# First attention's row loads: one transfer for a group's keys, four for its queries, all issued by SyncE

## The chip, the cores and the metric

The kernel runs on one core of one Trainium2 chip. The metric is the device time of one launch in microseconds (us), as the median of the runs; lower is better.

## What is computed

Two layers on 2048 rows of 128 numbers. The first layer's attention, with 16 heads of 8 numbers, is the part that the change touches:

```python
xn = _layernorm(x, axis=-1)
# s = _L0_attn_ref(xn, ...): kernel attention, all 2048 rows against all 2048 rows
qkv = (x @ w_qkv).reshape(Bx, Sx, H, 3 * HD)             # H = 16, HD = 8
q, k, v = jnp.split(qkv, 3, axis=-1)
scores = jnp.einsum('bhqd,bhkd->bhqk', q, k) / sqrt(HD)
w = jax.nn.relu(scores)
attn = w / (jnp.sum(w, axis=-1, keepdims=True) + KERN_EPS)
out = einsum(attn, v) @ w_out + b_out
y = x + out
s = layernorm(y) * gamma + beta
# g = silu(_L0_ffn_ref(xn, ...)): a routed block over 255 selected rows
x = x + s * g
# then the second layer: causal attention with 16 heads of 64, and a gated block
```

## The kernel before

The program is a row of blocks, each ended by a barrier of all engines: `prepare` (layer norm, projections), `routed0` (the routed block), `attention0` (the first attention), `between`, and the second attention. `prepare` splits the projected queries and keys into a high and a low part and stores them in device memory. Each of the four groups of four heads then wants two tiles of 128 partitions x 2048: for each head 32 partitions that hold every pairing of the query's two parts with the key's two parts, so that one matmul over 32 partitions gives the score. `load_rows` fills them; groups 0 and 1 are loaded from SyncE in `routed0`, group 3 from SyncE and group 2 from ScalarE's queue at the start of `attention0`. `attention0` makes 16 turns (four chunks of 512 queries, and in each the four groups in order), and every turn has 16 steps: TensorE's scores, ReLU on ScalarE and VectorE, TensorE's weighted sum. TensorE waits for a group's rows at the start of each of the first four turns, and ScalarE's ReLUs stand behind its own issues.

Of the kernel before, what the change touches and what calls it, by code (L numbers as in the profile page):

```python
# [16 lines left out]
S = 2048  # L17
# [5 lines left out]
H = 16  # L23
# [3 lines left out]
GH = 4  # L27
G = H // GH
VW = 32
LOADS = 2 * PARTS * GH  # L30
LN_EPS = 1e-5
KERN_EPS = 1e-6
RMS_EPS = 1e-6
# [42 lines left out]
def prepare(nc, a, sh):  # L76

    with ExitStack() as ctx:
# [49 lines left out]
        @block.sync  # L128
        def _(sp):
            for c in range(NC):  # L130
                sp.dma_start(sh.x[:, c * TC:(c + 1) * TC, :], x_view[:, c * TC:(c + 1) * TC, :])\
                    .then_inc(x_loaded[c], 16)
            sp.dma_start(wqkv[:, :], a["L0_attn_w_qkv"]).then_inc(w_loaded, 16)
            sp.dma_start(router_b[:, :], a["L0_ffn_router_w"].rearrange("d o -> (o d)").partition_broadcast(P))\
                .then_inc(router_loaded, 16)
            sp.dma_start(bias_b[:, :], a["L0_ffn_router_b"].partition_broadcast(P)).then_inc(router_loaded, 16)
            sp.dma_start(pos_own[:, :], pos_dram.rearrange("(t p) -> p t", p=P),
                         allow_slow_non_contiguous=True).then_inc(router_loaded, 16)
            sp.dma_start(pos_last[:, :], pos_dram[MP - 1:MP].partition_broadcast(P)).then_inc(router_loaded, 16)
            for m in range(2):  # L140
                for n in range(PARTS):

                    sp.wait_ge([high_done, low_done][n], NC * (m + 1))
                    sp.dma_start(sh.parts_dram[m, n], parts[:, m, n, :].bitcast(F32)).then_inc(parts_stored, 16)
            sp.wait_ge(parts_stored, 16 * 2 * PARTS)

        @block.gpsimd
# [92 lines left out]
def load_rows(queue, sh, group, q_rows, k_rows, loaded):  # L240

    for h in range(GH):
        head = slice((group * GH + h) * HD0, (group * GH + h + 1) * HD0)
        for n in range(PARTS):
            rows = slice(h * ROWS0 + n * PARTS * HD0, h * ROWS0 + (n + 1) * PARTS * HD0)
            queue.dma_start(q_rows[rows, :].bitcast(F32),
                         sh.parts_dram[0, n, head, :].unsqueeze(0).to_broadcast([PARTS, HD0, S]))\
                .then_inc(loaded, 16)
            queue.dma_start(k_rows[rows, :].bitcast(F32), sh.parts_dram[1, :, head, :]).then_inc(loaded, 16)


def join_moments(nc, sh, src, t0, tiles):
# [60 lines left out]
def attention0(nc, a, sh):  # L313

    with ExitStack() as ctx:
# [63 lines left out]
        @block.sync  # L379
        def _(sp):  # L380

            load_rows(sp, sh, 3, q_rows[3], k_rows[3], rows_loaded[3])
            sp.dma_start(sh.w_out[:, :], a["L0_attn_w_out"]).then_inc(sh.join_loaded, 16)
            for n, name in enumerate(("b_out", "gamma", "beta")):
                sp.dma_start(sh.rows[:, n, :], a["L0_attn_" + name].partition_broadcast(P)).then_inc(sh.join_loaded, 16)
            for n, name in enumerate(("w_gate", "w_up")):
                sp.dma_start(sh.w_int[:, n, :].rearrange("p (t d) -> p t d", d=D),
                             a["L1_ffn_" + name].rearrange("(t p) d -> p t d", p=P)).then_inc(sh.join_loaded, 16)
            sp.dma_start(sh.w_int[:, 2, :], a["L1_ffn_w_down"]).then_inc(sh.join_loaded, 16)
            load_heads_start(sp, a, sh)  # L390
# [107 lines left out]

        @block.scalar
        def _(act):  # L500
            load_rows(act, sh, 2, q_rows[2], k_rows[2], rows_loaded[2])

            def copy_out(turn):

                act.wait_ge(weighted, (turn + 1) * T)
                if turn:
                    act.wait_ge(out_turned, turn)
                nc.scalar.copy(sh.o_sb[:, :], out_bank[turn % 2]).then_inc(out_copied, 1)

            def copy_rows(c):  # L510
                act.wait_ge(o_turned, c + 1)
                if c:
                    act.wait_ge(projected, c)
                nc.scalar.copy(oT[:, :], out_bank[1]).then_inc(oT_done, 1)

            def deviation(c, n):
                at = slice(c * TC, (c + 1) * TC)
                act.wait_ge(var_done, 2 * c + n + 1)
                nc.scalar.activation(sh.root[:, n, at], sh.var_eps[:, n, at], ACT.Sqrt).then_inc(root_done, 1)

            for s in range(STEPS):
                turn, kt = divmod(s, T)
                if s >= WR:
                    act.wait_ge(weighted, s - WR + 1)
                for m in range(2):
                    n = 2 * s + m
                    act.wait_ge(scored, n + 1)
                    for i in range(2 if n in ON_ACT else 1):
                        nc.scalar.activation(w[:, s % WR, 2 * m + i, :], pair_bank[n % RING][i], ACT.Relu)\  # L529
                            .then_inc(act_relu, 1)  # L530
                if kt == LAG - 1 and turn:
                    copy_out(turn - 1)
                if s - COPY_O in JOIN:
                    copy_rows(JOIN[s - COPY_O])
                if s in AFTER and AFTER[s][1] == VARIANCE + 1:
                    deviation(AFTER[s][0], 0)
                if s in AFTER and AFTER[s][1] == VARIANCE_X + 1:
                    deviation(AFTER[s][0], 1)
# [1369 lines left out]
def build(nc, a, out):  # L1908
    with ExitStack() as ctx:
        sh = Shared()  # L1910

        def sb(name, shape, dt=F32):
            return ctx.enter_context(nc.sbuf_tensor(name, shape, dt))

        sh.x = sb("x", [P, T, D])
        sh.xa = sb("xa", [P, T, D + 2])
        sh.xnT = sb("xnT", [P, S])
        sh.g = sb("g", [P, T, D])
        sh.w_heads = sb("w_heads", [P, 3, H, HD1])

        sh.w_high, sh.w_low = (sb(name, [P, 2, H, HD1], F32R) for name in ("w_high", "w_low"))
        sh.x_high, sh.x_low = (sb(name, [P, S], F32R) for name in ("x_high", "x_low"))
        sh.wo = sb("wo", [P, H // 2, D])
        sh.row_o = sb("row_o", [P, D])
        sh.causal, sh.ident_b = (sb(name, [P, 2, P], BF16) for name in ("causal", "ident_b"))
        sh.ones_r = sb("ones_r", [P, P], F32R)
        sh.own_tile = sb("own_tile", [P, TC, P])
        sh.bias_rows = sb("bias_rows", [H // 2, 3 * P])
        sh.bias_loaded, sh.heads_loaded, sh.row_loaded, sh.wo_loaded = (
            ctx.enter_context(nc.semaphore(name))  # L1930
            for name in ("bias_loaded", "heads_loaded", "row_loaded", "wo_loaded"))
        sh.ident = sb("ident", [P, P])
        sh.ones = sb("ones", [P, P])
        sh.psum = ctx.enter_context(nc.psum_tensor("psum", [P, 8, C], F32))
        sh.bank = [sh.psum[:, b, :] for b in range(8)]
        sh.parts_dram = nc.dram_tensor("parts_dram", [2, PARTS, D, S], F32, kind="Internal").ap()
        with ExitStack() as layer0:
            def sb0(name, shape, dt=F32):
                return layer0.enter_context(nc.sbuf_tensor(name, shape, dt))

            sh.v0 = sb0("v0", [P, T, D])

            sh.v_cols = sb0("v_cols0", [P, T, GH, VW])
            sh.q_rows = [sh.x_high, sb0("q_rows1", [P, S], F32R)]
            sh.k_rows = [sh.x_low, sb0("k_rows1", [P, S], F32R)]
            sh.rows_loaded = [layer0.enter_context(nc.semaphore(f"rows_loaded{n}")) for n in range(2)]
            prepare(nc, a, sh)
            routed0(nc, a, sh)

            sh.o0 = sb0("o0", [P, 2, TC, G * GH * HD0])  # L1950
            sh.o_sb = sb0("o_sb", [P, C])
            sh.den = sb0("den", [P, TC, GH])
            sh.w_out = sb0("w_out", [P, D])
            sh.rows = sb0("rows", [P, 3, D])
            sh.w_int = sb0("w_int", [P, 3, F1], I32)
            sh.stats = sb0("stats_j", [P, T, 6])
            sh.moments = sb0("moments_j", [P, 2, T, 2])
            sh.var_eps, sh.root, sh.rstd, sh.shift = (
                sb0(name + "_j", [P, 2, T]) for name in ("var_eps", "root", "rstd", "shift"))
            sh.newton = sb0("newton_j", [P, T])  # L1960
            sh.join_loaded = layer0.enter_context(nc.semaphore("join_loaded"))
            attention0(nc, a, sh)
            between(nc, a, sh)
        attention1(nc, a, sh, out)
# [16 lines left out]
```

## Time and profile before

| | before |
|---|---|
| median of 3 runs | 1501.8 us |
| lowest to highest | 1497.62 to 1502.35 us |
| the profiled execution's own time | 1497.75 us |
| its span in the trace | 1495.9 us |
| PE busy | 1338.2 us (89%) |
| DVE busy | 1026.3 us (69%) |
| ACT busy | 730.9 us (49%) |
| POOL busy | 705.5 us (47%) |

PE is TensorE, PEld its weight loads, DVE VectorE, ACT ScalarE, POOL GpSimd, SP SyncE; a name with a q at its end (ACTq, SPq) is the engine's instruction stream when it issues a transfer. The profile is of one execution; its times are microseconds from the span's start. PEclk is the granted clock of TensorE as a share of full speed (2.4 GHz). The time in square brackets behind a row of a timeline is how long the engine was idle before it, and what ended that.

### The profile page before, as it was taken

The numbers are of one execution on the slowest core, as the hardware profiler recorded it, in microseconds if no ns is written. First come the engines' busy times: TensorE is split into PE (matmuls) and PEld (weight loads), VectorE is DVE, ScalarE is ACT, GpSimd is POOL, SyncE is SP. The second block draws the span as 40 slices with busy tenths as digits, with TensorE's granted clock in tenths as the row PEclk, the third lists the DMA queues.
The fourth block names the chain that finished last, engine by engine and source line by source line (L and its number), as shares of the span: only waits on it lengthen the run. The fifth ranks groups of instructions, "written<-read, shape, count | busy, mean of one in ns | idle before, by whom it ended". The sixth has DMA issues, their size and how long they took to land.

```text
span 1495.9 us, 25720 instructions
## 1 busy us (share of the span) xinstructions
PE 1338.2 (89%) x9954; PEld 701.7 (47%) x9954; DVE 1026.3 (69%) x1612; ACT 730.9 (49%) x1167; POOL 705.5 (47%) x521
## 2 busy tenths in 40 slices
PE   5398279999999999798999999999999999999895
PEld 3377212222222223655555555555656555555552
DVE  6875158888888887577676676676676666766762
ACT  2043057787777777443444444444434344444331
POOL 1100104201010010155878877867777678778686
PEclk9598679999999999999999999999999999999997
DMA  4210013000000000000000000000000000000000
GB/s 172 76 54 13 35 65 96 2 1 2 2 2 1 2 1 2 1 1 1 1 2 1 1 1 1 1 1 1 1 1 1 1 1 1 1 1 1 8 8 14
DMA packets 18182, 21.57 MB, mean 14 GB/s; under 512 B 7672, under 2 KB 15888, under 8 KB 16528
## 3 DMA queue, kind: packets, MB, share of 16 engines
q1 hardware_dynamic: 17776, 17.84, 3.5%
q8 instruction: 81, 1.33, 0.4%
q10 hardware_dynamic: 288, 2.10, 0.3%
q14 instruction: 37, 0.30, 0.1%
HBM read 14.70 MB, written 5.24 MB: 13 GB/s over the span
## 4 chain that ended last, share of the span: by engine, by line
PE 40%; DVE 10%; ACT 3%; POOL 2%; issue 1%; POOLq 0%; ACTq 0%
PE psum L1690 12%; PE psum L1668 11%; DVE part_max L1829 4%; PE psum L1620 4%; DVE inv L1850 4%; PE psum L1671 3%; ACT prob L1772 2%; PE psum L1652 2%; PE psum L1607 2%; POOL acc L1587 2%; PE psum L1643 2%; PE psum L1598 1%; DVE z L1853 1%; PE psum L1600 1%; PE psum L1599 1%; PE psum L1625 1%
## 5 line engine op out<-in xcount | busy, mean ns | idle before, releaser
L1587 POOL TENSOR_TENSOR acc<-acc,prob 128x1024 f32<-128x1024 f32 (+3 forms) x264 | 523.8, 1984 | 89.0 <-ACT prob L1772 57.4
L1772 ACT ACTIVATE prob<-psum 128x1024 f32<-128x1024 f32 (+1 forms) x320 | 283.6, 898 | 353.6 <-PE psum L1671 346.8
L1829 DVE TENSOR_REDUCE part_max<-psum 128x2 f32<-128x1024 f32 (+2 forms) x320 | 336.8, 1064 | 169.8 <-PE psum L1620 85.4
L578 DVE TENSOR_SCALAR w<-psum 128x512 f32<-128x512 f32 x472 | 304.9, 686 | 94.1 <-PE psum L433 79.7
L529 ACT ACTIVATE w<-psum 128x512 f32<-128x512 f32 x552 | 293.6, 600 | 121.3 <-PE psum L433 84.3
L453 PE MATMUL psum<-w,v_cols 128*32 128x512 f32 x2048 | 274.1, 608 | 0.0
L1690 PE MATMUL psum<-prob,v_pair 128*64 128x512 f32 (+3 forms) x1280 | 251.9, 536 | 5.7 <-POOL prob L1557 5.7
L1668 PE MATMUL psum<-q_hi,k_hi 64*128 64x512 f32 (+3 forms) x640 | 139.0, 430 | 30.7 <-DVE part_max L1829 21.2
L1690 PEld LDWEIGHTS psum<-prob,v_pair 128*64 128x64 f32 x1280 | 88.2, 138 | 151.0 <-issue 135.8
L1620 PE MATMUL psum<-k_hi,q_hi 64*128 64x512 f32 (+3 forms) x640 | 132.4, 410 | 5.8 <-DVE part_max L1829 4.3
L1850 DVE RECIPROCAL inv<-psum 128x512 f32<-128x512 f32 x32 | 107.3, 3353 | 41.4 <-PE psum L1643 41.4
L1668 PE MATMUL psum<-q_lo,k_hi 64*128 64x512 f32 (+3 forms) x640 | 119.3, 368 | 0.0
L1668 PE MATMUL psum<-q_hi,k_lo 64*128 64x512 f32 (+3 forms) x640 | 119.2, 368 | 0.0
L1671 PE MATMUL psum<-max_rows,ones_r 64*128 64x512 f32 (+3 forms) x640 | 118.7, 366 | 0.0
L433 PEld LDWEIGHTS psum<-q_rows,k_rows 32*128 32x128 f32 x768 | 39.9, 181 | 153.8 <-ACT w L529 147.2
L278 POOL TENSOR_SCALAR xa<-xa,rstd_j,shift_j 128x128 f32<-128x128 f32 x16 | 7.0, 454 | 213.9 <-DVE shift_j L270 213.9
L433 PE MATMUL psum<-q_rows,k_rows 32*128 32x512 f32 x768 | 101.1, 493 | 0.1
L1668 PEld LDWEIGHTS psum<-q_hi,k_hi 64*128 64x128 f32 x640 | 61.3, 188 | 78.4 <-DVE part_max L1829 47.6
L1620 PEld LDWEIGHTS psum<-k_hi,q_hi 64*128 64x128 f32 x640 | 61.2, 187 | 77.4 <-issue 40.8
L1557 POOL TENSOR_SCALAR_AFFINE_SELECT prob<-prob 128x256 f32<-128x256 f32 x128 | 51.5, 409 | 87.9 <-ACT prob L1772 87.1
L1583 POOL TENSOR_TENSOR acc<-prob 128x1024 f32<-128x1024 f32 x24 | 57.2, 2385 | 43.6 <-ACT prob L1772 42.0
L453 PEld LDWEIGHTS psum<-w,v_cols 128*32 128x32 f32 x2048 | 40.6, 108 | 63.7 <-ACT w L529 53.6
(278 smaller groups left out, 1437.6 us busy)
## 6 DMA issues: line engine op xcount, KB each, us to landing
parts_dram<-parts SPq DMA_DIRECT2D x4, 1024.0 KB, 4.7
q_rows<-parts_dram SPq DMA_DIRECT2D x16, 128.0 KB
k_rows<-parts_dram SPq DMA_DIRECT2D x16, 128.0 KB
x<-in_L_attn_x SPq DMA_DIRECT2D x4, 256.0 KB, 4.0
mask<-in_L_ffn_attention_mask SPq DMA_DIRECT2D x1, 1024.0 KB, 5.4
x_high<-parts_dram SPq DMA_DIRECT2D x8, 128.0 KB
x_low<-parts_dram SPq DMA_DIRECT2D x8, 128.0 KB
q_rows<-parts_dram ACTq DMA_DIRECT2D x8, 128.0 KB
```

The costliest lines, as they stand in the source:

```text
L433: last = nc.tensor.matmul(pair_bank[n % RING][i], k_rows[group][rows, kt * P:(kt + 1) * P], q_rows[group][rows, qc * C:(qc + 1) * C], star ...
L453: last = nc.tensor.matmul(out_bank[turn % 2][h * VW:(h + 1) * VW, :], v_cols[group][:, kt, h, :], w[:, s % WR, h, :], start=(kt == 0), sto ...
L529: nc.scalar.activation(w[:, s % WR, 2 * m + i, :], pair_bank[n % RING][i], ACT.Relu)\
L578: nc.vector.tensor_scalar(w[:, s % WR, 2 * m + 1, :], pair_bank[n % RING][1], 0.0, None, ALU.max)\
L1587: nc.gpsimd.tensor_tensor(sums, sums, prob[:, s % PR, :, q0:C], ALU.add).then_inc(summed, 1)
L1620: last = nc.tensor.matmul(to[:, m, 0:n], q_hi[HALF[m], i * P:(i + 1) * P], k_hi[hp % 2][HALF[m], c * C:c * C + n], start=True, stop=not di ...
L1668: nc.tensor.matmul(to[:, m, q0:C], left[HALF[m], keys], right[HALF[m], at], start=n == 0, stop=False)
L1671: last = nc.tensor.matmul(to[:, m, q0:C], ones_r[HALF[m], :], max_rows[HALF[m], at], start=False, stop=True)
L1690: last = nc.tensor.matmul(out_bank[HALF[m], q0:C], v_pair[hp % 2][:, kt, HALF[m]], prob[:, s % PR, m, q0:C], start=kt == 0, stop=kt == (qc ...
L1772: nc.scalar.activation(prob[:, s % PR, :, q0:C], unit_both[n % RING][:, :, q0:C], ACT.Exp, scale=SCALE)\
L1829: nc.vector.tensor_reduce(part_max[:, :, i, c], unit_both[n % RING][:, :, 0:cols], AX_X, ALU.max)\
L1850: nc.vector.reciprocal(inv[:, :], side_bank).then_inc(inv_done, 1)
```

## The change

Device memory gets two layouts, one for queries (`[D, PARTS, S]`) and one for keys (`[H, PARTS, HD0, S]`), in place of one for both. With them a group's keys come in one transfer, each source row going to two neighbouring partitions, and its queries in four, one for each head, each a block of 16 rows that is written twice. The same bytes land. The order of the pairings in a head's 32 partitions differs, in both tiles alike. Group 2's load moves from ScalarE's queue to SyncE's, ahead of group 3's.

```diff
-LOADS = 2 * PARTS * GH
+LOADS = GH + 1
@@ prepare
                     sp.wait_ge([high_done, low_done][n], NC * (m + 1))
-                    sp.dma_start(sh.parts_dram[m, n], parts[:, m, n, :].bitcast(F32)).then_inc(parts_stored, 16)
+                    to = sh.q_dram[:, n, :] if m == 0 else sh.k_dram[:, n, :, :]
+                    sp.dma_start(to, parts[:, m, n, :].bitcast(F32)).then_inc(parts_stored, 16)
@@ load_rows
     for h in range(GH):
         head = slice((group * GH + h) * HD0, (group * GH + h + 1) * HD0)
-        for n in range(PARTS):
-            rows = slice(h * ROWS0 + n * PARTS * HD0, h * ROWS0 + (n + 1) * PARTS * HD0)
-            queue.dma_start(q_rows[rows, :].bitcast(F32),
-                         sh.parts_dram[0, n, head, :].unsqueeze(0).to_broadcast([PARTS, HD0, S]))\
-                .then_inc(loaded, 16)
-            queue.dma_start(k_rows[rows, :].bitcast(F32), sh.parts_dram[1, :, head, :]).then_inc(loaded, 16)
+        q_parts = sh.q_dram[head].rearrange("j n s -> (j n) s")
+        queue.dma_start(q_rows[h * ROWS0:(h + 1) * ROWS0, :].bitcast(F32),
+                        q_parts.unsqueeze(0).to_broadcast([PARTS, PARTS * HD0, S])).then_inc(loaded, 16)
+    k_parts = sh.k_dram[group * GH:(group + 1) * GH].rearrange("h n j s -> (h n j) s")
+    queue.dma_start(k_rows[:, :].bitcast(F32),
+                    k_parts.unsqueeze(1).to_broadcast([GH * PARTS * HD0, PARTS, S])).then_inc(loaded, 16)
@@ attention0, sync
+            load_rows(sp, sh, 2, q_rows[2], k_rows[2], rows_loaded[2])
             load_rows(sp, sh, 3, q_rows[3], k_rows[3], rows_loaded[3])
@@ attention0, scalar
-            load_rows(act, sh, 2, q_rows[2], k_rows[2], rows_loaded[2])
-
@@ build
-        sh.parts_dram = nc.dram_tensor("parts_dram", [2, PARTS, D, S], F32, kind="Internal").ap()
+        sh.q_dram = nc.dram_tensor("q_dram", [D, PARTS, S], F32, kind="Internal").ap()
+        sh.k_dram = nc.dram_tensor("k_dram", [H, PARTS, HD0, S], F32, kind="Internal").ap()
```

## Rows read from the trace of the kernel before

**Rows 1.** Timeline at the start of `attention0`: start, duration, engine, line, output<-input [idle before].

```profile
160.56 0.73 PE L433 MATMUL psum<-x_high,x_low 32*128 32x512 f32 x6 [2.12 <-PEq L593]
...
197.19 3.06 ACT L529 ACTIVATE w<-psum 128x512 f32<-128x512 f32 x6 [36.93 <-issue]
197.84 1.77 PE L433 MATMUL psum<-x_high,x_low 32*128 32x512 f32 x6 [36.55 <-ACT w L529]
```

**Rows 2.** Timeline: one transfer's issue alone, one beside the other queue's; group 1's first matmuls.

```profile
92.21 2.11 SPq L246 DMA_DIRECT2D q_rows<-parts_dram  x1
...
188.58 4.27 ACTq L246 DMA_DIRECT2D q_rows<-parts_dram  x1
...
221.35 0.50 PE L433 MATMUL psum<-q_rows,k_rows 32*128 32x512 f32 x4
```

**Rows 3.** Table by windows: length, busy (instructions) of PE, PEld, DVE, ACT, POOL, PEclk, DMA share, GB/s.

```profile
200.00:202.00 2.00, 2.00 (x12) 0.29 (x4) 0.56 (x1) 0.25 (x1) 0.00 (x0) 0.50 0.14 57
...
210.00:220.00 10.00, 10.00 (x88) 2.43 (x88) 8.34 (x14) 7.90 (x16) 0.00 (x0) 1.00 0.16 62
```

## The prediction

> At the start of the first attention nothing but an instruction stream bounds the kernel. TensorE makes its first scores at 160.56 us and then idles 36.55 us for ScalarE's ReLU, and ScalarE idles 36.93 us on its own issues, the 16 transfers of group 2 [rows 1]. They are slow because the queue is full: one takes 4.27 us to issue beside SyncE's, 2.11 us where a queue ran alone [rows 2].
>
> The change takes these issues out of ScalarE's stream, so the 36.55 us go whole. Behind the stall TensorE also runs at half clock until about 204 us: 12 matmuls in 2 us against 88 in 10 us later [rows 3], so some 6 us at 6.0 for each us instead of 8.8 cost another 1.9 us. Without the idle time that should go too. Sum: 38.5 us less.
>
> What could be given back is a wait for rows, which are now wanted sooner. A turn takes 221.35 - 197.84 = 23.5 us [rows 1, 2], so group 2 is wanted near 161 + 47 = 208 us and group 3 near 231 us. At the pace of a queue alone, 2.11 us for 128 KB, the two groups' 4 MB (32 x 128 KB) need 34 and 68 us [rows 2]: they land at 195 and 229 us, still in time, and the wider transfers should only shorten that. The margin of group 3 at this bound is small, 2 us. The stores and the loads of groups 0 and 1 lie off the path.
>
> The strongest way to a slower kernel: the new shapes run at half that pace, 4.27 us for 128 KB even alone [rows 2]; group 2 then lands at 229 us and group 3 at 297 us, TensorE waits 21 and 45 us, and the time is about 1501.8 - 38.5 + 66 = 1529 us.
>
> I predict 1462 us, from 1454 to 1471; faster 0.95, within 0.3% 0.02, slower 0.03.

## The result, and the profile after

| | before | after |
|---|---|---|
| median | 1501.43 us (4 runs) | 1462.71 us (4 runs) |
| lowest to highest | 1497.62 to 1502.35 us | 1461.59 to 1467.72 us |
| after / before | | 0.9753, 95% interval 0.9725 to 0.9781 |
| the profiled execution's own time | 1497.75 us | 1467.72 us |
| its span | 1495.9 us | 1465.8 us |

The kernel became 38.7 us faster. The two traces differ by 30.1 us only: each kernel's own executions differ by 5 to 6 us, and the traced one is among the fastest of before and is the slowest of after (mean granted clock 0.966, against 0.969 in its other three). A second trace of after, below, has a span of 1460.0 us.

The same start of the first attention as in [rows 1], in the timeline of after (start, duration, engine, line, output<-input, [idle before <-what ended it]):

```profile
164.27 2.51 SPq L246 DMA_DIRECT2D q_rows<-q_dram  x4
164.33 0.73 PE L435 MATMUL psum<-x_high,x_low 32*128 32x512 f32 x6 [2.12 <-PEq L593]
164.86 2.56 ACT L529 ACTIVATE w<-psum 128x512 f32<-128x512 f32 x5 [0.83 <-PE psum L435]
165.70 1.92 PE L435 MATMUL psum<-x_high,x_low 32*128 32x512 f32 x6 [0.64 <-DVE w L578]
```

ScalarE's first ReLU comes 0.83 us after the first scores in place of 36.93 us, and TensorE idles 0.64 us in place of 36.55.

SyncE's issues of the row loads and group 1's first matmuls, against [rows 2]. A transfer is now up to eight times as large, so a line's duration stands for more bytes:

```profile
166.83 0.55 SPq L249 DMA_DIRECT2D k_rows<-k_dram  x1
167.42 10.25 SPq L246 DMA_DIRECT2D q_rows<-q_dram  x4
177.72 10.64 SPq L249 DMA_DIRECT2D k_rows<-k_dram  x1
188.40 2.39 SPq L385 DMA_DIRECT2D w_out<-in_L_attn_w_out  x1
...
190.07 0.50 PE L435 MATMUL psum<-q_rows,k_rows 32*128 32x512 f32 x4
```

SyncE is held by its queue now (10.25 us for four issues and 10.64 us for one), where it costs nothing, and is through with both groups at 188.40 us. Group 1 is used from 190.07 us, so groups 2 and 3 are wanted some 23 and 46 us behind that. All that TensorE waited for from 160 to 262 us (us in total, times, longest) is the barrier and VectorE, and no rows:

```profile
PE psum L435 <- PEq L593: 2.1, 1, 2.1
PE psum L435 <- DVE w L578: 0.6, 1, 0.6
```

The clock at the start of the first attention, against [rows 3] (windows: length, busy and instructions of PE, PEld, DVE, ACT, POOL, PEclk, DMA share, GB/s):

```profile
163.00:165.00 2.00, 0.67 (x6) 0.33 (x6) 0.51 (x3) 0.77 (x2) 0.71 (x1) 1.00 0.00 0
165.00:167.00 2.00, 1.15 (x8) 0.56 (x6) 2.00 (x4) 2.00 (x5) 2.00 (x4) 1.00 0.10 16
167.00:171.00 4.00, 4.00 (x19) 0.80 (x22) 2.29 (x5) 1.78 (x4) 3.07 (x6) 0.50 0.80 238
171.00:175.00 4.00, 4.00 (x28) 0.84 (x24) 1.97 (x4) 1.57 (x4) 0.00 (x0) 0.65 0.27 78
```

A stretch at half clock (0.50) is there again, without the long idle time ahead of it.

One thing got worse. SyncE's first issue of the routed block stood at 33.09 us before; before, and then after, in the timelines:

```profile
21.26 6.23 SPq L144 DMA_DIRECT2D parts_dram<-parts  x4
33.09 0.38 SPq L717 DMA_DIRECT2D mask<-in_L_ffn_attention_mask  x1
```

```profile
26.55 1.28 SPq L145 DMA_DIRECT2D k_dram<-parts  x2
36.87 0.39 SPq L717 DMA_DIRECT2D mask<-in_L_ffn_attention_mask  x1
```

and what SyncE waited for at the end of `prepare`, before and after, in the list of waits (us in total, times, longest):

```profile
SPq L78 <- DMA parts_dram<-parts: 5.2, 1, 5.2
```

```profile
SPq L78 <- DMA k_dram<-parts: 8.6, 1, 8.6
```

SyncE waits 3.4 us longer for the stores, and the next block starts 3.8 us later. From issue to landing the page of after gives the two query stores a median of 4.7 us, as the four stores had before, and the two key stores 7.8 us.

By stages, from the start of SyncE's mask load, of TensorE's first score and of its first matmul of `between` in each trace:

| trace | prepare ends | routed block | first attention | rest | span |
|---|---|---|---|---|---|
| before | 33.1 | 127.5 | 425.0 | 910.3 | 1495.9 |
| after | 36.9 | 127.5 | 390.1 | 911.4 | 1465.8 |
| after, second trace | 36.2 | 125.9 | 388.5 | 909.5 | 1460.0 |
| the move alone | 33.7 | 131.4 | 402.5 | 912.0 | 1479.6 |
| after, group 2 on ScalarE | 36.3 | 126.0 | 392.1 | 909.3 | 1463.7 |
| key layout alone | 36.9 | 127.4 | 408.7 | 909.4 | 1482.5 |
| key layout and the move | 36.2 | 125.9 | 388.6 | 909.4 | 1460.1 |
| after, old key store | 33.2 | 127.5 | 388.5 | 912.7 | 1461.9 |

### The profile page after: what moved, and what is told of

It is laid out like the page before. It is cut to its first block, busy times and chain, and to the rows that moved or that the text cites. A ratio compares the mean times of both kernels' runs of the same rounds, so it can differ in the third digit from the quotient of the medians.

```text
span 1465.8 us, 25676 instructions
## 1 busy us (share of the span) xinstructions
PE 1340.9 (91%) x9954; PEld 704.1 (48%) x9954; DVE 1026.0 (70%) x1612; ACT 731.0 (50%) x1167; POOL 705.1 (48%) x521
## 3 DMA queue, kind: packets, MB, share of 16 engines
q1 hardware_dynamic: 18032, 19.94, 4.3%
## 4 chain that ended last, share of the span: by engine, by line
PE 41%; DVE 10%; ACT 3%; POOL 2%; issue 1%; POOLq 0%; ACTq 0%
PE psum L1690 12%; PE psum L1668 12%; PE psum L1620 4%; DVE part_max L1829 4%; DVE inv L1850 4%; PE psum L1671 3%; ACT prob L1772 2%; PE psum L1652 2%; PE psum L1607 2%; POOL acc L1587 2%; PE psum L1643 2%; PE psum L1598 1%; DVE z L1853 1%; PE psum L1600 1%; PE psum L1599 1%; PE psum L1625 1%
```

## Experiments

### after_again: the kernel after, unchanged

Its edit: none.

> The kernel after, unchanged, for a second trace and as the yardstick of the other three on one chip. The traced execution of it took 1467.7 us and the three others 1461.6 to 1462.9 us at a slightly higher mean clock. Theory 1 (the 5 us are stretches at half clock that come in some executions only): another trace near 1462.6 us keeps the routed block's start at 36.9 us, and differs from the first in the clock of some stretch. Theory 2 (the key store is slow in some executions only): the start of the routed block moves back to near 33 us in a trace near 1462.6 us.

Measured: 1464.68 us (1461.81 to 1472.18); before on this chip 1497.61 us (1496.13 to 1503.92); ratio 0.9781, interval 0.9737 to 0.9825. The start of the routed block stays late (36.17 us), and no wait of TensorE in the first attention is over 0.64 us behind the barrier's 2.12:

```profile
36.17 0.39 SPq L717 DMA_DIRECT2D mask<-in_L_ffn_attention_mask  x1
...
162.04 0.73 PE L435 MATMUL psum<-x_high,x_low 32*128 32x512 f32 x6 [2.12 <-PEq L593]
163.42 1.69 PE L435 MATMUL psum<-x_high,x_low 32*128 32x512 f32 x6 [0.64 <-DVE w L578]
...
186.24 0.51 PE L435 MATMUL psum<-q_rows,k_rows 32*128 32x512 f32 x4
```

and its half-clock stretch is shorter than in the first trace (windows as above):

```profile
165.00:170.00 5.00, 5.00 (x34) 1.04 (x32) 2.95 (x6) 2.23 (x5) 2.78 (x6) 0.66 0.83 220
170.00:175.00 5.00, 5.00 (x48) 1.27 (x40) 4.55 (x8) 3.93 (x8) 0.00 (x0) 1.00 0.12 49
```

So theory 1: the late store is in both traces, and clocks make the rest. From 146.2 to 156.2 us, late in the routed block, the granted clock was 0.91, where the first trace had 0.68 (146.9 to 156.9 us), and the routed block is 1.6 us shorter. The first attention is 1.6 us shorter too, nearly all of it in its first turn (from the first matmul behind the short wait to group 1's first, 24.4 us in the first trace and 22.8 in this one).

### issue_only: the move alone

```diff
@@ attention0 of before, sync
+            load_rows(sp, sh, 2, q_rows[2], k_rows[2], rows_loaded[2])
             load_rows(sp, sh, 3, q_rows[3], k_rows[3], rows_loaded[3])
@@ attention0, scalar
-            load_rows(act, sh, 2, q_rows[2], k_rows[2], rows_loaded[2])
```

> The kernel before with one part of the change alone: group 2's load is issued by SyncE ahead of group 3's, with the old layout and the old 16 transfers of 128 KB for a group. Theory 1 (ScalarE's own issues are the whole cost): the wait of 36.55 us at the start of the first attention goes, and since the new key store is not in it either, the time is that of the change or a few us less: 1456 to 1464 us, with no wait of TensorE for rows over 1 us (group 2 lands by 195 us and is wanted near 208; group 3 by 229, wanted near 231). Theory 2 (the wider transfers are needed as well): at the old pace on one queue the rows of group 3 come late and TensorE waits for them 5 us or more at the start of turn 3; the time is 1467 us or more.

Measured: 1479.62 us (1475.57 to 1481.72), ratio 0.9861, interval 0.9830 to 0.9892: 18.0 us gained, where the kernel after gained 32.9 us on this chip. ScalarE's wait is gone, and a new one stands at the start of turn 3. Its timeline:

```profile
165.06 0.73 PE L434 MATMUL psum<-x_high,x_low 32*128 32x512 f32 x6 [2.12 <-PEq L593]
166.43 1.98 PE L434 MATMUL psum<-x_high,x_low 32*128 32x512 f32 x6 [0.64 <-DVE w L578]
...
188.18 5.66 SPq L249 DMA_DIRECT2D k_rows<-parts_dram  x1
...
207.42 6.59 SPq L249 DMA_DIRECT2D k_rows<-parts_dram  x1
...
222.64 2.07 SPq L384 DMA_DIRECT2D w_out<-in_L_attn_w_out  x1
...
248.37 0.90 PE L434 MATMUL psum<-q_rows,k_rows 32*128 32x512 f32 x4 [10.45 <-DMA k_rows<-parts_dram]
```

and its windows while the rows are loaded:

```profile
185.00:205.00 20.00, 20.00 (x168) 5.30 (x172) 16.76 (x29) 15.64 (x31) 0.00 (x0) 1.00 0.13 54
205.00:225.00 20.00, 20.00 (x172) 5.14 (x164) 16.89 (x29) 15.99 (x31) 0.00 (x0) 1.00 0.13 55
```

Theory 2 holds, as far as the old shapes are not enough; which part of the new ones is needed, the last two experiments show. The 32 transfers took from 165.0 us until TensorE could go on at 248.4 us, 2.6 us each, at 54 GB/s and a DMA share of 0.13, two engines of 16. SyncE was through with issuing them at 222.64 us; behind that the last ones still had to land. Once SyncE was held, most issues took the 2.11 us of the prediction, but from 188.18 to 207.42 us eight of them took 19.2 us, 2.4 us each, since one of every eight takes 5.7 us or more. The first attention is 14.0 us longer than the 388.5 us of after in its second trace: the wait is 10.45 us of it, the first turn is 1.4 us longer, and behind the wait the clock is at half again (four scores take 0.90 us where four take 0.50). The routed block was also 3.9 us longer in this trace, at a granted clock of 0.50 for 20 us where before had 0.64 and 0.68; the change does not touch it.

### shape_only: the kernel after with group 2's load on ScalarE

```diff
@@ attention0 of after, sync
-            load_rows(sp, sh, 2, q_rows[2], k_rows[2], rows_loaded[2])
@@ attention0, scalar
+            load_rows(act, sh, 2, q_rows[2], k_rows[2], rows_loaded[2])
```

> The kernel after with the move undone: ScalarE issues group 2's load again, as five transfers in place of 16. Theory 1 (a queue takes some nine issues at once and holds the engine only beyond that; five fit): ScalarE is held about 3 us, which nearly all fall into the start of the block; 1463 to 1468 us. Theory 2 (what holds ScalarE is the bytes that the queue still has to move, so the same 2 MB beside SyncE's hold it as long): ScalarE is idle on its own issues 20 us or more, and the time is 1480 us or more.

Measured: 1466.95 us (1465.65 to 1468.18), ratio 0.9780, interval 0.9752 to 0.9807. Its timeline at the start of the first attention:

```profile
162.32 3.46 ACTq L246 DMA_DIRECT2D q_rows<-q_dram  x4
165.81 0.60 ACTq L249 DMA_DIRECT2D k_rows<-k_dram  x1
166.45 3.06 ACT L529 ACTIVATE w<-psum 128x512 f32<-128x512 f32 x6 [4.40 <-issue]
167.10 1.77 PE L434 MATMUL psum<-x_high,x_low 32*128 32x512 f32 x6 [4.02 <-ACT w L529]
```

Theory 2 is refuted. The same 2 MB go through ScalarE's queue beside SyncE's, and nearly all of it was still to be moved when the fifth issue was through at 166.41 us (28 GB/s from its first issue on, some 0.1 MB); yet ScalarE was idle for 4.40 us only, the five issues themselves. That agrees with theory 1, but whether a queue counts transfers, or the packets that each engine gets, this run does not tell. What held it before was the seven issues behind the first nine: they took 3.7 to 4.3 us each ([rows 2] has one), the first nine 0.6 to 1.4.

### key_store: the new layout of the keys alone

```diff
@@ before, prepare
-                    sp.dma_start(sh.parts_dram[m, n], parts[:, m, n, :].bitcast(F32)).then_inc(parts_stored, 16)
+                    sp.dma_start(sh.parts_dram[n] if m == 0 else sh.k_dram[:, n, :, :], parts[:, m, n, :].bitcast(F32)).then_inc(parts_stored, 16)
@@ load_rows
-                         sh.parts_dram[0, n, head, :].unsqueeze(0).to_broadcast([PARTS, HD0, S]))\
+                         sh.parts_dram[n, head, :].unsqueeze(0).to_broadcast([PARTS, HD0, S]))\
...
-            queue.dma_start(k_rows[rows, :].bitcast(F32), sh.parts_dram[1, :, head, :]).then_inc(loaded, 16)
+            queue.dma_start(k_rows[rows, :].bitcast(F32), sh.k_dram[group * GH + h]).then_inc(loaded, 16)
... (and the two declarations in build)
```

> The kernel before with the new layout of the keys in device memory alone: the two key stores write it (16 blocks of 8 rows each), the 16 key loads of a group read it in the old shape, and everything else, with ScalarE's issues, is as before. Theory 1 (the new key store costs the 3.8 us by which the routed block starts later in the trace after): the two key stores land 7.8 us after their issue in the median in place of 4.7, the routed block starts near 36.9 us in place of 33.1, and the time is 3 to 5 us above that of before, about 1505 us. Theory 2 (those 3.8 us are chance, or come with the query store): the block starts near 33.1 us, and the time is that of before.

Measured: 1484.15 us (1483.14 to 1488.14), ratio 0.9899, interval 0.9869 to 0.9929: 13.5 us faster, which neither theory had. Half of theory 1 holds: the key stores land after 7.8 us, and the routed block starts at 36.93 us. What both missed is that the key loads changed too (eight of a group's 16 transfers; the text above has 16 of them). The two parts of a head's keys lie in one block of 16 rows now, and ScalarE is held 21.11 us in place of 36.93:

```profile
171.96 0.61 ACTq L246 DMA_DIRECT2D q_rows<-parts_dram  x1
172.61 2.64 ACTq L249 DMA_DIRECT2D k_rows<-k_dram  x1
175.28 5.50 ACTq L246 DMA_DIRECT2D q_rows<-parts_dram  x1
180.81 4.29 ACTq L249 DMA_DIRECT2D k_rows<-k_dram  x1
185.15 3.06 ACT L529 ACTIVATE w<-psum 128x512 f32<-128x512 f32 x6 [21.11 <-issue]
185.80 1.77 PE L433 MATMUL psum<-x_high,x_low 32*128 32x512 f32 x6 [20.73 <-ACT w L529]
```

Thirteen issues (the last of them at 171.96 us) pass before one is held, where nine did before. TensorE's wait is 15.8 us shorter and the block's start 3.8 us later, 12 us together; the medians show 13.5. The key loads use all 16 DMA engines, as the packets of ScalarE's queue show: before they were 288 for 16 transfers, 18 each, and with 18 for each of the eight query loads the 400 here leave 32 for each key load, its 16 rows and 16 more. The page's line of that queue, and the window with the DMA share:

```profile
q10 hardware_dynamic: 400, 2.10, 0.7%
```

```profile
165.00:175.00 10.00, 0.07 (x2) 0.00 (x0) 1.76 (x3) 0.00 (x0) 5.06 (x9) 0.60 0.85 115
```

The share says how busy the engines are and not what they move: it is 0.85 in place of 0.13, and the rate is 115 GB/s in place of 52 to 54, about twice.

### key_store_issue: the key layout and the move, still 16 transfers for a group

```diff
@@ attention0 of key_store, sync
+            load_rows(sp, sh, 2, q_rows[2], k_rows[2], rows_loaded[2])
             load_rows(sp, sh, 3, q_rows[3], k_rows[3], rows_loaded[3])
@@ attention0, scalar
-            load_rows(act, sh, 2, q_rows[2], k_rows[2], rows_loaded[2])
```

> The kernel before with the new key layout and with group 2's load on SyncE, but still with 16 transfers for a group: its key loads read 16 rows that lie in one block, its query loads keep the old two-engine shape. Theory 1 (what makes the rows come in time once SyncE issues everything is that the keys' bytes go over all 16 DMA engines, not that a group has fewer transfers): SyncE is through with the 32 issues some 45 us after it began, TensorE waits for no rows (under 1 us), and the time is that of the kernel after, 1460 to 1468 us. Theory 2 (the number of transfers sets how late the rows come): TensorE waits for group 3's rows about 10 us again, as with the move alone (10.45 us), and the time is 1473 us or more.

Measured: 1463.05 us (1462.04 to 1468.53), ratio 0.9780, interval 0.9752 to 0.9807 (before on this chip 1496.92 us, 1495.74 to 1501.96). SyncE is through at 197.43 us, 35 us after it began, and the 0.64 us is TensorE's longest wait behind the barrier:

```profile
162.10 0.73 PE L434 MATMUL psum<-x_high,x_low 32*128 32x512 f32 x6 [2.12 <-PEq L593]
163.48 1.70 PE L434 MATMUL psum<-x_high,x_low 32*128 32x512 f32 x6 [0.64 <-DVE w L578]
...
197.43 0.89 SPq L384 DMA_DIRECT2D w_out<-in_L_attn_w_out  x1
```

Theory 1 holds, and SyncE is through sooner than the 45 us it gave: with 32 transfers for two groups the time is that of after. So the number of transfers is not what makes the rows late on one queue. Two things changed with the keys' layout, the number of engines that carry them and the block of 16 rows that they are read from; the next run separates these.

### old_key_store: the kernel after with the old key store

```diff
@@ after, prepare
-                    to = sh.q_dram[:, n, :] if m == 0 else sh.k_dram[:, n, :, :]
+                    to = sh.q_dram[:, n, :] if m == 0 else sh.k_dram[n]
@@ load_rows, in the loop over h
-    k_parts = sh.k_dram[group * GH:(group + 1) * GH].rearrange("h n j s -> (h n j) s")
-    queue.dma_start(k_rows[:, :].bitcast(F32),
-                    k_parts.unsqueeze(1).to_broadcast([GH * PARTS * HD0, PARTS, S])).then_inc(loaded, 16)
+        for n in range(PARTS):
+            rows = slice(h * ROWS0 + n * PARTS * HD0, h * ROWS0 + (n + 1) * PARTS * HD0)
+            queue.dma_start(k_rows[rows, :].bitcast(F32),
+                            sh.k_dram[n, head].unsqueeze(1).to_broadcast([HD0, PARTS, S])).then_inc(loaded, 16)
... (LOADS = GH + PARTS * GH, and k_dram declared as [PARTS, D, S])
```

> The kernel after with the keys in device memory in the layout of before, so that the two key stores have the old shape (128 rows); a group's keys then come in eight transfers of 16 partitions in place of one. Theory 1 (the new key store costs 3 to 4 us ahead of a barrier, on the path to the end): the routed block starts near 33 us in place of 36.2 to 36.9, TensorE still waits for no rows, and the time is 2 to 4 us below that of the kernel after, 1458 to 1462 us. Theory 2 (what the store costs is given back in the routed block, which took 125.8 and 127.5 us in the two traces of after): the routed block starts near 33 us, but the first attention starts at 162 us or later, and the time is that of after.

Measured: 1462.59 us (1459.95 to 1465.09), ratio 0.9764, interval 0.9742 to 0.9786. The stores land in 4.7 us again, and the routed block starts at 33.18 us:

```profile
33.18 0.38 SPq L718 DMA_DIRECT2D mask<-in_L_ffn_attention_mask  x1
```

```profile
160.70 0.73 PE L436 MATMUL psum<-x_high,x_low 32*128 32x512 f32 x6 [2.12 <-PEq L594]
162.06 1.91 PE L436 MATMUL psum<-x_high,x_low 32*128 32x512 f32 x6 [0.64 <-DVE w L579]
```

That is 3.0 to 3.7 us earlier than in the traces of after, and 1.3 to 3.6 us at the start of the first attention. The whole time does not decide: on this chip the kernel with the new key store and 16 transfers for a group took 1463.05 us, 0.5 us more, the interval overlaps those of after, and the rest of this trace is 3.2 us longer than in the second one of after, with a window of 100 us at a clock of 0.95 behind the first attention. That the store's delay reaches the end is plausible and not shown.

The run also shows how many engines the keys need. They lie in device memory as before, TensorE waited for no rows, and SyncE was through at 196.18 us. Its queue has 18224 packets, 192 more than in after (18032). A key load of 1 MB has 144 packets: with group 2 on ScalarE, that queue had 280 for one such load and four query loads of 34 (32 rows and two). So the 32 key loads have 4 x 144 + 192 = 768, 24 each: 16 rows and eight more, eight engines. Half of the engines was enough for the keys, and the new layout in device memory is not needed for it.

## Why the prediction was right, and which of its steps were not

**The main cause is the one that was named, and it was sized rightly.** The prediction said that TensorE idles 36.55 us at the start of the first attention only because ScalarE, whose ReLU it needs, is issuing 16 transfers for group 2, and that the move takes this idle time away whole. It did: TensorE idled 0.64 us there. In a second trace of the kernel after, the first attention took 36.6 us less than before (425.0 us before, 388.5 after): 35.9 us of idle time, and 0.7 us in the turn behind it. How long ScalarE is held, not which engine issues, is the cost: with group 2 left on ScalarE but in five transfers, ScalarE was held 4.40 us, TensorE waited 4.02 us and the kernel took 1466.95 us, beside 1464.68 us for the kernel after on the same chip. With the new key layout alone (the 16 rows of a head's keys in one block of device memory) and still 16 transfers from ScalarE, it was held 21.11 us and the first attention took 408.7 us. Four traces, with waits for ScalarE of 36.55, 20.73, 4.02 and none, give stages of 425.0, 408.7, 392.1 and 388.5 us.

**That the rows come in time even in the old shapes was wrong.** The prediction held that at the old pace, 2.11 us for 128 KB, the last rows would land 68 us after the first issue, 2 us ahead of their use, and that the wider transfers would only shorten that. With the move alone (SyncE issues group 2's load, everything else as before), the 32 transfers took 83.4 us (from 165.0 to 248.4), 2.6 us each, and TensorE waited 10.45 us for group 3's keys. The kernel took 1479.6 us, on a chip where before took 1497.6 and after 1464.7 us: 18.0 us of a gain of 32.9. The pace of 2.11 us was that of a common issue, and every eighth took 5.7 us or more, so that eight took 19.2 us, 2.4 us each; and when the last was issued, 25.7 us before TensorE could go on, some transfers had still to land. The forecast's total survived because the new loads mend this: with the key layout and the move, and still 16 transfers for a group, TensorE waited for no rows and the kernel took 1463.05 us. With the old key layout put back in the kernel after, and the keys loaded over eight engines, it waited for none either (1462.59 us, on the same chip). So two things make the gain: ScalarE doesn't issue, and the keys' bytes go over more DMA engines than two, 16 in the kernel after, where eight are enough. That there are fewer transfers is not needed for it once SyncE issues them.

The traces show the engines. Before, ScalarE's queue has 288 packets for 16 transfers of 16 rows each, so 18 for each: 16 rows and two more. While only row loads ran, the DMA share was 0.13, two engines of 16:

```profile
q10 hardware_dynamic: 288, 2.10, 0.3%
```

The 4.27 us for an issue beside SyncE's are twice the 2.11 us alone for the same reason: with both queues at work the share was still 0.12 to 0.13 and the rate 52 to 54 GB/s. With the keys in one block, the queue had 400 packets, which leaves 32 for each key load, 16 rows and 16 more, and the share was 0.85. The Trainium skill, "DMA: Bandwidth & Descriptors", section "Why a DMA increments its semaphore by 16 and not by 1", says that a transfer is spread over the largest number of engines, up to 16, that divides the size of the slowest dimension that is not 1 on both sides. The old loads have a slowest dimension of 2 (two copies, or two parts), and the trace agrees with its 18 packets and its 0.13. In the new layout two parts of eight rows are one run of 16 rows, and the trace agrees with its 32 packets. With the old layout put back the keys are read as eight rows for two partitions each, and the trace agrees with 24 packets, 16 rows and eight more. The queries keep a leading dimension of 2, and the share in the windows of after from 175 to 185 us is 0.13 and 0.14.

**The 1.9 us of half clock went in part at most.** The prediction added them as the after-effect of the idle time. In the kernel after, the granted clock was 1.00 until 167 us, 0.50 from 167 to 171 us, and 0.65 in the next 4 us, though TensorE had idled no more than 2.12 us at the barrier. Ahead of the fall it had run 6 matmuls in 2 us, then 8. In the second trace the slow stretch was there too, but shorter: 0.66 on average from 165 to 170 us and 1.00 behind that. The first turn (the 16 steps of group 0, up to group 1's first matmul) took 23.5 us from the end of the wait before, and 24.4 and 22.8 us in the two traces of after: 0.9 us lost in one, 0.7 us gained in the other. What failed is the step from "a half-clock stretch follows the wait" to "the wait is its only cause"; the thin start of the block is followed by one too.

**The stores are not off the path.** The prediction said that they are. `prepare` ends with a barrier behind them. The two key stores land 7.8 us after their issue in the new layout, 4.7 in the old, and the routed block starts 2.5 to 3.8 us later in every trace with the new one (36.2 to 36.9 us, against 33.1, 33.2 and 33.7). With the old key store put back in the kernel after, and its keys loaded in eight transfers, it started at 33.18 us. The whole time (1462.59 us) does not show it: with the new key store and 16 transfers for a group the same chip gave 1463.05 us.

**The sum, then, is right in part by luck.** Predicted: 36.55 + 1.9 = 38.5 us, which from 1501.8 us gives 1463.3, and a time of 1462 us. Measured: 38.7 us and 1462.71 us on one chip, 32.9 us on another (1497.61 to 1464.68, interval of the ratio 0.9737 to 0.9825). The lowest times differ by 36.0 us on the first (1497.62 to 1461.59) and by 34.3 on the second (1496.13 to 1461.81), so some 3 us of the 38.7 are scatter. The traces with spans of 1495.9 and 1460.0 us differ by 35.9: 36.6 from the first attention, less 3.1 for the later end of `prepare`, and 1.6 and 0.8 from the stages beside it, which the change does not touch. The 1.9 us that went in part at most and the 3.1 us that were not foreseen are both smaller than the scatter of the executions.

**The strongest rival did not come.** It had the new shapes at half the old pace, with the rows late and about 1529 us. A wait for rows did come from the old shapes on one queue (10.45 us), which the prediction had thought safe; in the new shapes SyncE was through with both groups in 24 us.

## What to carry to other kernels

Look at what else stands in the stream of an engine that issues transfers: ScalarE's first nine issues cost 0.6 to 1.4 us each and the seven behind them 3.7 to 4.3 us, all ahead of work that TensorE needed. When loads are moved to one queue, size their landing by the whole stretch of bytes (4 MB in 83.4 us here) and not by the time of one issue, and look at how many DMA engines a shape uses: a leading dimension of 2 held 128 KB to two of them. A layout that makes a load wide may make its store slow, so look at both, above all where a barrier stands behind the store.

## What the runs showed of the hardware that was not expected

- A store of 128 partitions x 8 KB lands in 4.7 us into 128 rows that are 16 KB apart (the queries), and in 7.8 us into 16 blocks of eight rows, the blocks 128 KB apart (the keys). The same windows, before and after, in which the key stores run (the last two numbers are DMA share and GB/s):

```profile
28.00:30.00 2.00, 1.98 (x16) 1.79 (x16) 1.17 (x2) 0.00 (x0) 0.00 (x0) 1.00 0.95 397
30.00:32.00 2.00, 0.00 (x0) 0.00 (x0) 0.69 (x1) 0.00 (x0) 0.00 (x0) 1.00 1.06 451
```

```profile
28.00:30.00 2.00, 1.96 (x16) 1.86 (x16) 1.27 (x2) 0.00 (x0) 0.00 (x0) 1.00 1.07 213
30.00:32.00 2.00, 0.09 (x1) 0.00 (x0) 0.69 (x1) 0.00 (x0) 0.00 (x0) 1.00 0.91 287
```

  In these windows the engines are as busy and move half to two thirds of the bytes. Why was not tried.
- ScalarE took nine issues of 128 KB before one was held, and 13 where half of them went over 16 engines. The bytes moved faster there, too (115 GB/s against 52), so how much a queue holds at once, and whether in transfers or in packets, stays open.
- More engines do not give the bytes in proportion. Key loads over 16 engines into 16 partitions, beside query loads over two, moved 115 GB/s at a DMA share of 0.85; with the 1 MB key load into 128 partitions the kernel after moved 238 GB/s at 0.80 (167 to 171 us). Why was not tried.
- A granted clock of 0.50 follows a thin start of a stage as well as an idle one: it came in the traces whose wait there was 0.64 us, and lasted longer in one of after than in the other, and in that whose wait was 36.55 us.
